# The order of TensorE's work inside an expert tile: all four inner groups, two outer ones, the turning of the next rows, the last two outer ones

## The chip, the core and the metric

The kernel runs on one core of one Trainium2 chip. The metric is the device time of one execution in microseconds (us); lower is better. Of several runs the median is given.

## What is computed

A gated cross-attention block followed by a gated mixture of experts, for 8 batches of 512 tokens of width 256. The change lies wholly in the mixture of experts, which is this part of the reference (the rest is cut):

```python
logits = x_flat @ router_w + router_b            # 4096 rows of 256, 8 experts
probs = jax.nn.softmax(logits, axis=-1)
top_w, top_idx = jax.lax.top_k(probs, TOP_K)     # TOP_K = 2
comb = jnp.sum(top_w[..., None] * jax.nn.one_hot(top_idx, E, dtype=x.dtype), axis=1)
for e in range(E):
    h = jax.nn.gelu(x_flat @ expert_up[e].T, approximate=False)   # 256 -> 1024
    out_e = h @ expert_down[e].T                                  # 1024 -> 256
    output = output + comb[:, e:e + 1] * out_e
```

## The kernel before, in words

The attention of the eight batches comes first. Each token's normalised row is scattered by an indirect DMA into a DRAM table `routed`, once for each of its two experts, so that every expert finds its rows in one piece. Then comes the expert stage. It goes over the eight experts, and for each over tiles of 256 rows (`TILE`); how many tiles an expert has is counted on the chip, and each engine loops over its own copy of the count. With the data of these runs there are 36 tiles: tiles 0 and 1 belong to expert 0 and are written out ahead of the loops (in `few_last`), the other 34 run in the loops of `expert`.

Each engine has its own program and they meet at semaphores. A tile has these steps, named here as in the code:

- `transpose_x` (TensorE, line 1277): four transposes turn the 256 rows in `xe` so that the width lies on the partitions. It is done one tile ahead, for tile T + 1. ScalarE copies the result as rounded fp32 (`high_x`, line 784), VectorE makes the rest (`low_x`, line 1863); both go to `xet_r`.
- `up(T, par, p, bank)` (TensorE): an inner group. It makes 256 of the 1024 hidden values for the 256 rows: 12 matmuls of 128x256, with the weights `up_r` held in the array and `xet_r` moving. They are 12 because each product is built of three fp32r products (`three`, high by high, low by high, high by low). The PSUM banks of the four groups are `UPB = [0, 1, 2, 6]`.
- `gelus` (ScalarE, lines 789 and 790) and `low_h` (VectorE, line 1868) turn the bank into the high and the low part of `hr_r`.
- `down(T, par, p, DOWN)` (TensorE): an outer group, 12 matmuls of 128x256 with `hr_r` held in the array and `dn_r` moving, added up over the four groups in banks 3 and 4. The first one also waits until VectorE has read the sum of the tile before (`y_done`, line 1291).
- VectorE scales the sum by the gate (line 1928), and GpSimd adds it to the output rows by two indirect DMAs (line 2105).

All matmuls of both kinds are recorded at line 837, the helper `mm`; they are told apart by their tiles (`xet_r,up_r` is inner, `dn_r,hr_r` is outer). In the first tile of experts 1 to 6, and in tile 1, ScalarE and VectorE also split the weights of the next expert (lines 799 and 1872), one part after each of the four groups.

TensorE's order is written out by hand in `tile`: inner 0, 1, 2, outer 0, inner 3, outer 1, the transposes, outer 2, outer 3. Tile 0 does not use `tile`. It has its own order in `few_last`: inner 0 and 1 amid the end of the attention, later inner 2 and 3, a small matmul in `count_rows`, outer 0 and 1, the transposes, outer 2 and 3. Its inner groups use banks 6, 7, 6, 7.

Of the kernel before, what the change touches and what calls it, by code (L numbers as in the profile page):

```python
# [109 lines left out]
def xattn_moe(nc, t):  # L110
# [3 lines left out]
    with ExitStack() as ctx:  # L114
# [145 lines left out]
        UPB = [0, 1, 2, 6]  # L260
        DOWN = [ps[:, 3 + half, 0:D] for half in range(2)]
# [573 lines left out]
        def _(pe):  # L835
            def mm(o, a, b_, start, stop):
                return pe.matmul(o, a, b_, start=start, stop=stop, skip_group_check=True)  # L837

            def three(o, a_h, a_l, b_h, b_l, parts):

                n = 0
                for k in parts:
                    for x_, y_ in ((a_h, b_h), (a_l, b_h), (a_h, b_l)):
                        ins = mm(o, x_(k), y_(k), n == 0, n == 3 * len(parts) - 1)
                        n += 1
                return ins
# [384 lines left out]
            def few_last(w, w_end):  # L1231
# [31 lines left out]
                down(0, 0, 2, DOWN)  # L1263
                down(0, 0, 3, DOWN)
                tile(1, 0)

            def count_rows():
# [3 lines left out]
            def transpose_x(n, src=None):  # L1271
                pe.wait_ge(s["x_dma"], 16 * n + 16)
                pe.wait_ge(s["xt_lo"], n + 1)
                rows = xe[:, :, :] if not isinstance(n, int) or n >= EARLY else xe_early[:, 2 * n:2 * n + 2, :]
                for k in range(KD):
                    for h in range(2):
                        ins = pe.transpose(ps[:, 5, k * TILE + h * P:k * TILE + (h + 1) * P], rows[:, h, k * P:(k + 1) * P], ident[:, :])  # L1277
                ins.then_inc(s["xt_full"], 1)

            def up(T, par, p, bank):  # L1280
                pe.wait_ge(s["act_f"], 4 * T + p + (1 if bank == UPB[p] else 3))
                for c in range(2 * p, 2 * p + 2):
                    ins = three(ps[:, bank, (c % 2) * TILE:(c % 2 + 1) * TILE],
                                lambda k: up_r[par][:, 0, k, c * P:(c + 1) * P], lambda k: up_r[par][:, 1, k, c * P:(c + 1) * P],
                                lambda k: xet[:, 0, k, :], lambda k: xet[:, 1, k, :], range(KD))
                ins.then_inc(s["up_full"], 1)

            def down(T, par, p, halves):
                pe.wait_ge(s["h_lo"], 4 * T + p + 1)
                if p == 0:  # L1290
                    pe.wait_ge(s["y_done"], T + 1)
                for half in range(2):
                    n_ = 0
                    for c in range(2):
                        hs = slice(c * TILE + half * P, c * TILE + (half + 1) * P)
                        for a, b_ in ((0, 0), (1, 0), (0, 1)):
                            ins = mm(halves[half], hr[:, a, p, hs], dn_r[par][:, b_, 2 * p + c, :],
                                     p == 0 and n_ == 0, p == 3 and n_ == 5)
                            n_ += 1
                ins.then_inc(s["down_done"], 1)  # L1300

            def tile(T, par):
                pe.wait_ge(s["xt_lo"], T + 2)
                for p in range(3):
                    up(T, par, p, UPB[p])
                down(T, par, 0, DOWN)
                up(T, par, 3, UPB[3])
                down(T, par, 1, DOWN)
                transpose_x(T + 1)
                down(T, par, 2, DOWN)  # L1310
                down(T, par, 3, DOWN)
# [6 lines left out]
            def expert(e, par):  # L1318
                n = pe.value_load(tiles_i[0:1, bass.ds(e, 1)], min_val=1, max_val=TOK // TILE)
                base_ = pe.value_load(tiles_i[0:1, bass.ds(e + E, 1)], min_val=0, max_val=2 * TOK // TILE + E + EARLY)  # L1320
                wait_reg(pe, s["w_lo"], 4 * e + 4)
                with pe.Fori(0, n) as i:
                    tile(pe.snap(base_ + i), par)
# [862 lines left out]
```

## Time and profile before

| | |
|---|---|
| median of 3 runs | 708.58 us (708.39 to 708.97) |
| the profiled execution's own time | 711.91 us |
| its span, first to last instruction | 710.1 us |
| TensorE matmul busy in the span | 640.4 us, 90% |
| mean granted TensorE clock | 0.966 of full speed |
| expert tiles | 36, of 96 matmuls of 128x256 and 4 transposes each |

The span lies 1.8 us under the profiled execution's own time, and that time is 3.3 us (0.5%) above the median. In the pages and the trace, PE is a matmul of TensorE and PEld a weight load, DVE is VectorE, ACT is ScalarE, POOL is GpSimd and SP is the engine that issues most DMAs. Matmuls are pipelined: the duration of one is far longer than the distance to the next one's start, so the pace is read from starts.

### The profile page before, as it was taken

Reading aid. Unit: us, or ns where it says so; the run is one execution under the profiler, and the core shown is the slowest. Engines: PE = TensorE matmul, PEld = TensorE weight load, DVE = VectorE, ACT = ScalarE, POOL = GpSimd, SP = SyncE. Lnnn points to the kernel's source line nnn. Section 1 sums busy time; section 2 is a strip of 40 time slices with the busy share of each in tenths; the row PEclk is TensorE's granted clock in tenths of the full one; section 3 lists DMA queues with packets and bytes.
Section 4 is the critical chain, followed back from the end, with each engine's and each line's share of the span. In section 5 each row is a group of like instructions: output and inputs, shape, how many; then the busy total and the mean of one; then the engine's idle time right before and its main releaser. Section 6 shows DMA issues by size and latency. Waiting matters only on the chain.

```text
span 710.1 us, 15340 instructions
## 1 busy us (share of the span) xinstructions
PE 640.4 (90%) x5119; PEld 578.7 (81%) x5120; DVE 412.3 (58%) x1024; ACT 348.8 (49%) x625; POOL 223.8 (32%) x180
## 2 busy tenths in 40 slices
PE   2688999989899676799999999999999999999993
PEld 1556667666566476799999999999999999999993
DVE  5757988889889887545436363363363363333331
ACT  4346747546565523554436363554363454444440
POOL 2500032424424427772313131313232222223231
PEclk9989999989999887999999999999999999999997
DMA  7441323324236216476325353335262323232232
GB/s 238 123 160 33 108 56 124 123 69 148 83 105 193 78 67 218 125 212 177 54 42 154 63 156 58 45 65 145 46 163 47 46 46 46 47 45 50 42 53 23
DMA packets 74255, 68.81 MB, mean 97 GB/s; under 512 B 27120, under 2 KB 68592, under 8 KB 74224
## 3 DMA queue, kind: packets, MB, share of 16 engines
q1 hardware_dynamic: 51616, 33.97, 17.1%
q0 software_dynamic: 14736, 21.90, 16.1%
q10 hardware_dynamic: 7872, 12.58, 5.3%
q8 instruction: 12, 0.20, 0.1%
q14 instruction: 19, 0.16, 0.1%
HBM read 39.85 MB, written 25.56 MB: 92 GB/s over the span
## 4 chain that ended last, share of the span: by engine, by line
PE 65%; DVE 17%; issue 7%; POOL 4%; ACT 3%; DMA 2%; DVEq 1%; POOLq 0%; SPq 0%; ACTq 0%
PE ps L837 61%; DVE st L1352 2%; DVE MX L1687 2%; PE ps L1277 2%; PE ps L899 2%; POOL routed L2047 2%; DMA raw<-in_mask 1%; DVE OT_r L1715 1%; DVE lg L1536 1%; POOL out_rows L2056 1%; DVE x L1724 1%; POOL routed L1995 1%; ACT xn L539 1%; ACT prob L686 1%; DVE mv L1355 1%
## 5 line engine op out<-in xcount | busy, mean ns | idle before, releaser
L837 PE MATMUL ps<-dn_r,hr_r 128*128 128x256 f32 x1728 | 222.5, 281 | 0.0
L837 PE MATMUL ps<-xet_r,up_r 128*128 128x256 f32 x1728 | 215.0, 281 | 5.4 <-issue 4.9
L837 PEld LDWEIGHTS ps<-xet_r,up_r 128*128 128x128 f32 x1728 | 207.2, 191 | 7.2 <-issue 6.7
L837 PEld LDWEIGHTS ps<-dn_r,hr_r 128*128 128x128 f32 x1728 | 209.5, 188 | 0.0
L2105 POOL DMA_INDIRECT out_rows<-ye,meta x68 | 106.9, 1572 | 280.6 <-DVE ye L1928 261.0
L1868 DVE TENSOR_TENSOR hr_r<-hf,hr_r 128x512 fp32r<-128x512 f32 x144 | 99.6, 692 | 157.1 <-ACT hf L790 157.0
L789 ACT ACTIVATE hr_r<-ps 128x512 fp32r<-128x512 f32 x144 | 86.6, 601 | 192.6 <-PE ps L837 192.5
L790 ACT ACTIVATE hf<-ps 128x512 f32<-128x512 f32 x144 | 86.2, 599 | 0.0
L1995 POOL DMA_INDIRECT routed<-pay,slot_i x56 | 54.4, 971 | 66.3 <-DVEq L1588 51.1
L1928 DVE TENSOR_SCALAR ye<-ps,meta 128x256 f32<-128x256 f32 x68 | 29.8, 480 | 53.2 <-PE ps L837 49.7
L837 PE MATMUL ps<-KD_r,qb_r 128*128 128x512 f32 x192 | 53.1, 416 | 5.0 <-issue 2.9
L837 PEld LDWEIGHTS ps<-KD_r,qb_r 128*128 128x128 f32 x192 | 35.1, 195 | 18.7 <-issue 8.4
L1987 POOL TENSOR_TENSOR xres<-xres,gbo_b 128x1024 f32<-128x1024 f32 x7 | 17.2, 2459 | 93.2 <-DMA xres<-in_x 92.9
L1687 DVE TENSOR_REDUCE MX<-ps 128x8 f32<-128x512 f32 x64 | 40.9, 678 | 0.7 <-PE ps L837 0.3
L1863 DVE TENSOR_TENSOR xet_r<-ps,xet_r 128x512 fp32r<-128x512 f32 x37 | 25.6, 691 | 19.4 <-ACT xet_r L784 19.2
L837 PE MATMUL ps<-wo_r,OT_r 128*128 128x256 f32 x192 | 29.0, 307 | 6.5 <-ACT prob L686 4.6
L837 PEld LDWEIGHTS ps<-wo_r,OT_r 128*128 128x128 f32 x192 | 26.4, 210 | 10.2 <-ACT prob L686 6.0
L686 ACT ACTIVATE prob<-ps 128x512 f32<-128x512 f32 x64 | 32.2, 628 | 4.7 <-PE ps L837 4.3
L784 ACT ACTIVATE xet_r<-ps 128x512 fp32r<-128x512 f32 x37 | 22.4, 605 | 24.3 <-PE ps L1277 24.3
L837 PEld LDWEIGHTS ps<-xt_r,wq_r 128*128 128x128 f32 x96 | 18.6, 201 | 14.1 <-issue 10.4
L837 PE MATMUL ps<-xt_r,wq_r 128*128 128x512 f32 x96 | 25.6, 419 | 3.1 <-DVE xt_r L1458 2.1
L539 ACT ACTIVATE xn<-xin,nw 128x256 f32<-128x256 f32 x36 | 18.7, 590 | 15.9 <-DVE nw L1375 15.8
(186 smaller groups left out, 664.4 us busy)
## 6 DMA issues: line engine op xcount, KB each, us to landing
xe<-routed SPq DMA_DIRECT2D x35, 265.0 KB, 2.8
up_raw<-in_up ACTq DMA_DIRECT2D x6, 1024.0 KB, 6.2
dn_raw<-in_down ACTq DMA_DIRECT2D x6, 1024.0 KB, 8.8
xin<-in_x SPq DMA_DIRECT2D x10, 512.0 KB, 3.5
out_rows<-x SPq DMA_DIRECT2D x8, 512.0 KB, 6.0
xres<-in_x SPq DMA_DIRECT2D x7, 512.0 KB, 5.2
ctv_r<-ct_r SPq DMA_DIRECT2D x16, 128.0 KB
up_raw<-in_up SPq DMA_DIRECT2D x2, 1024.0 KB, 6.1
```

The source lines that it names most:

```text
L539: ins = nc.scalar.activation(dst[:, q, 0:D], x_[:, q, :], ACT.Identity, scale=nw[:, 1, k, q:q + 1], bias=nw[:, 4, k, q:q + 1])
L686: nc.scalar.activation(prob[:, m, p, :], ps[:, w.bank(item), :], ACT.Exp, scale=SCALE).then_inc(free[w.bank(item)], 1)
L784: nc.scalar.activation(xet[:, 0, :, :], ps[:, 5, :].rearrange("p (k n) -> p k n", k=2), ACT.Copy).then_inc(s["xt_hi"], 1)
L789: nc.scalar.activation(hr[:, 0, p, :], ps[:, bank, :], ACT.Gelu)
L790: nc.scalar.activation(hf[:, p, :], ps[:, bank, :], ACT.Gelu).then_inc(s["act_f"], 1)
L837: return pe.matmul(o, a, b_, start=start, stop=stop, skip_group_check=True)
L1687: v.tensor_reduce(MX[:, q, :].rearrange("p (g r) -> p g r", r=32)[:, :, 2 * m:2 * m + 2], bank.rearrange("p (g x n) -> p g x n", g=4, x=2) ...
L1863: v.tensor_tensor(xet[:, 1, :, :], ps[:, 5, :].rearrange("p (k n) -> p k n", k=2), xet[:, 0, :, :].bitcast(F32), ALU.subtract).then_inc(s[ ...
L1868: v.tensor_tensor(hr[:, 1, p, :], hf[:, p, :], hr[:, 0, p, :].bitcast(F32), ALU.subtract).then_inc(s["h_lo"], 1)
L1928: ins = v.tensor_scalar(ye[:, half, :], ps[:, 3 + half, 0:D], meta[:, half, bass.ds(e + 1, 1)], None, ALU.mult)
L1995: pool.indirect_dma_start(routed, bass.IndirectOffsetOnAxis(ap=slot_i[:, slots, j, q:q + 1], axis=0), src[:, q, :], None).then_inc(s["scat ...
L2105: pool.indirect_dma_start(out, bass.IndirectOffsetOnAxis(ap=meta[:, half, 0:1].bitcast(I32), axis=0), ye[:, half, :], None, compute_op=ALU ...
```

## The change

In `tile`, inner group 3 moves ahead of outer group 0. Nothing else changes: the same instructions, the same waits in each group, the same banks.

```diff
@@ -1301,11 +1301,10 @@
             def tile(T, par):
                 pe.wait_ge(s["xt_lo"], T + 2)
-                for p in range(3):
+                for p in range(4):
                     up(T, par, p, UPB[p])
-                down(T, par, 0, DOWN)
-                up(T, par, 3, UPB[3])
-                down(T, par, 1, DOWN)
+                for p in range(2):
+                    down(T, par, p, DOWN)
                 transpose_x(T + 1)
                 down(T, par, 2, DOWN)
                 down(T, par, 3, DOWN)
```

On TensorE, in the loop over an expert's tiles, from inner group 2 to the transposes, before the change (`REGISTER_ALU` is the queue working out the value that is waited for):

```order
L837 MATMUL ps<-xet_r,up_r 128x256 [waits act_f]
L837 MATMUL ps<-xet_r,up_r 128x256 x11
L1291 REGISTER_ALU [waits h_lo]
L837 MATMUL ps<-dn_r,hr_r 128x256 [waits y_done]
L837 MATMUL ps<-dn_r,hr_r 128x256 x11
L1281 REGISTER_ALU
L837 MATMUL ps<-xet_r,up_r 128x256 [waits act_f]
L837 MATMUL ps<-xet_r,up_r 128x256 x11
L837 MATMUL ps<-dn_r,hr_r 128x256 [waits h_lo]
L837 MATMUL ps<-dn_r,hr_r 128x256 x11
L1272 ISA
L1277 MATMUL ps<-fixed,xe 128x128 [waits xt_lo,x_dma]
```

The same place with the change:

```order
L837 MATMUL ps<-xet_r,up_r 128x256 [waits act_f]
L837 MATMUL ps<-xet_r,up_r 128x256 x11
L1281 REGISTER_ALU
L837 MATMUL ps<-xet_r,up_r 128x256 [waits act_f]
L837 MATMUL ps<-xet_r,up_r 128x256 x11
L1291 REGISTER_ALU [waits h_lo]
L837 MATMUL ps<-dn_r,hr_r 128x256 [waits y_done]
L837 MATMUL ps<-dn_r,hr_r 128x256 x11
L837 MATMUL ps<-dn_r,hr_r 128x256 [waits h_lo]
L837 MATMUL ps<-dn_r,hr_r 128x256 x11
L1272 ISA
L1277 MATMUL ps<-fixed,xe 128x128 [waits xt_lo,x_dma]
```

The 12 matmuls of inner group 3 now stand ahead of the two waits of outer group 0, and outer groups 0 and 1 follow one another. The other engines' programs are unchanged.

## Rows read from the trace of the kernel before

**Rows 1.** The page: TensorE's share, and the two costliest groups of instructions.
```profile
PE 640.4 (90%) x5119; PEld 578.7 (81%) x5120; DVE 412.3 (58%) x1024; ACT 348.8 (49%) x625; POOL 223.8 (32%) x180
...
L837 PE MATMUL ps<-dn_r,hr_r 128*128 128x256 f32 x1728 | 222.5, 281 | 0.0
L837 PE MATMUL ps<-xet_r,up_r 128*128 128x256 f32 x1728 | 215.0, 281 | 5.4 <-issue 4.9
```

**Rows 2.** Busy times by stretch, the 32 tiles that follow one another.
```profile
core 0: us, PE busy (x) PEld busy (x) DVE busy (x) ACT busy (x) POOL busy (x), PEclk, DMA share, GB/s
...
325.33:695.30 369.97, 368.54 (x3178) 367.34 (x3177) 160.68 (x243) 174.42 (x307) 100.41 (x64) 1.00 0.37 75
```

**Rows 3.** Timeline of PE, one tile: start, length (us), count at the end.
```profile
418.82 4.26 PE L837 MATMUL ps<-xet_r,up_r 128*128 128x256 f32 x36
422.91 1.53 PE L837 MATMUL ps<-dn_r,hr_r 128*128 128x256 f32 x12
424.27 1.58 PE L837 MATMUL ps<-xet_r,up_r 128*128 128x256 f32 x12
425.69 1.58 PE L837 MATMUL ps<-dn_r,hr_r 128*128 128x256 f32 x12
427.11 0.60 PE L1277 MATMUL ps<-fixed,xe 128*128 128x128 f32 x4
427.46 3.08 PE L837 MATMUL ps<-dn_r,hr_r 128*128 128x256 f32 x24
430.37 4.26 PE L837 MATMUL ps<-xet_r,up_r 128*128 128x256 f32 x36
```

**Rows 4.** Timeline of all engines in that tile: the other engines, outer 2 and 3.
```profile
419.33 0.88 DVE L1928 TENSOR_SCALAR ye<-ps,meta 128x256 f32<-128x256 f32 x2 [0.84 <-PE ps L837]
...
421.51 0.69 DVE L1868 TENSOR_TENSOR hr_r<-hf,hr_r 128x512 fp32r<-128x512 f32 x1 [1.31 <-ACT hf L790]
...
427.78 2.75 PE L837 MATMUL ps<-dn_r,hr_r 128*128 128x256 f32 x22
...
428.37 0.69 DVE L1863 TENSOR_TENSOR xet_r<-ps,xet_r 128x512 fp32r<-128x512 f32 x1 [0.67 <-ACT xet_r L784]
```

**Rows 5.** Timeline of PE, tile 0: inner groups 0 and 1; the end of 3, outer 0 and 1.
```profile
256.68 3.07 PE L837 MATMUL ps<-xet_r,up_r 128*128 128x256 f32 x24
...
276.20 0.62 PE L837 MATMUL ps<-xet_r,up_r 128*128 128x256 f32 x4
276.66 0.18 PE L837 MATMUL ps<-Rb,onesb 128*128 128x8 bf16 x1
...
276.70 3.08 PE L837 MATMUL ps<-dn_r,hr_r 128*128 128x256 f32 x24
279.61 0.60 PE L1277 MATMUL ps<-fixed,xe_early 128*128 128x128 f32 x4
```

**Rows 6.** Timeline of PE, tile 2 and the transposes of tile 3.
```profile
299.62 5.97 PE L837 MATMUL ps<-xet_r,up_r 128*128 128x256 f32 x36 [3.55 <-issue]
305.42 1.53 PE L837 MATMUL ps<-dn_r,hr_r 128*128 128x256 f32 x12
306.78 1.58 PE L837 MATMUL ps<-xet_r,up_r 128*128 128x256 f32 x12
308.20 1.58 PE L837 MATMUL ps<-dn_r,hr_r 128*128 128x256 f32 x12
...
322.01 0.66 PE L1277 MATMUL ps<-fixed,xe 128*128 128x128 f32 x4 [0.26 <-DMA xe<-routed]
```

**Rows 7.** Timeline at the end of expert 2's first tile, which also splits weights.
```profile
382.81 0.68 DVE L1863 TENSOR_TENSOR xet_r<-ps,xet_r 128x512 fp32r<-128x512 f32 x1
...
383.72 2.47 PEld L837 LDWEIGHTS ps<-xet_r,up_r 128*128 128x128 f32 x21
```

**Rows 8.** Timeline at the start of tile 1, where TensorE waited for VectorE.
```profile
282.58 0.69 DVE L1863 TENSOR_TENSOR xet_r<-ps,xet_r 128x512 fp32r<-128x512 f32 x1 [0.17 <-DVE tiles_i L1906]
...
283.33 2.35 PEld L837 LDWEIGHTS ps<-xet_r,up_r 128*128 128x128 f32 x20 [0.49 <-DVE xet_r L1863]
```

## The prediction

> **What bounds the kernel now.** I read the page first: TensorE is busy 90% of the span, and the two dearest groups are the inner and the outer matmuls of the expert tiles, 1728 of each, with next to no idle time before them [rows 1]. Then the busy times by stretch: over the 32 tiles that run without a break TensorE is busy 368.54 of 369.97 us at a granted clock of 1.00, the 2.4 GHz level, while VectorE and ScalarE work less than half of it [rows 2]. So in this stretch the time is the number of TensorE's matmuls times their pace. A wait that the new order removes is worth something only if there is one; a change of pace is worth its full length.
>
> Next the timeline of one tile, for both. A tile goes from 418.82 to 430.37, 11.55 us [rows 3]. Outer group 0 starts at 422.91. It waits for VectorE's low part of hidden group 0, which is done at 421.51 + 0.69 = 422.20, and for the read-out of the tile before, done at 419.33 + 0.88 = 420.21 [rows 3, 4]. Both are early, by 0.7 and 2.7 us. The next tile's rows are ready at 428.37 + 0.69 = 429.06, and it starts at 430.37. No group waits.
>
> The **pace** is what I did not expect. The reader should divide the distances between starts [rows 3]:
> - inner 0 to 2: 422.91 - 418.82 = 4.09 us for 36, 113.6 ns each;
> - outer 0: 1.36 us for 12, 113.3 ns;
> - inner 3: 1.42 us for 12, 118.3 ns;
> - outer 1: 1.42 us for 12, 118.3 ns;
> - outer 2 and 3: 430.37 - 427.46 = 2.91 us for 24, 121 ns.
>
> In the last one the first two steps behind the transposes take 427.78 - 427.46 = 0.32 us; the other 22 take 430.37 - 427.78 = 2.59 us, 118 ns [rows 3, 4]. So TensorE has two paces at one granted clock, some 4.5 ns apart. The first 48 matmuls of a tile are fast, the last 48 slow. The turn comes at inner group 3, and all the tiles of the stretch that I went through show it.
>
> **What sets the pace?** Three rows of other tiles narrow it. (a) Not which operands are read: tile 0 runs inner groups 0 and 1 with the same weights in 3.07 us for 24, as long a block as the slow pair outer 2 and 3 (3.08 us), and its outer 0 and 1 take 279.61 - 276.70 = 2.91 us, the slow figure, though outer 0 is fast everywhere else [rows 3, 5]. Both stand right behind short matmuls. (b) Not the kind of group either: the last four matmuls of inner 3 in tile 0 take 276.66 - 276.20 = 0.46 us, 115 ns, near the fast pace [rows 5]. (c) Not the time since the fast pace began: tile 2 spends 5.80 us on its first 36, much of it at the low clock, and still turns at inner 3: outer 0 takes 1.36 us, inner 3 takes 1.42 us [rows 6]. I read the pace as a state of the pipeline of weight loads and matmuls that the predecessors set. Short matmuls and transposes set the slow one. The switch from outer to inner at a tile's start sets the fast one, and the switch from outer 0 to inner 3 in mid-tile sets the slow one. Inner to inner (0 to 1 to 2), inner to outer (2 to 0, 3 to 1) and outer to outer (2 to 3) have kept what there was. This is a reading of the rows, not a known mechanism.
>
> **The change, part by part.**
> 1. Removed: the switch from outer 0 to inner 3. If it alone caused the turn, inner 3 stays fast behind inner 2, and outer 0 and 1 stay fast behind it; the transposes then set the slow pace for outer 2 and 3 as now. Two groups of 12 go from 1.42 to 1.36 us: 2 x 0.06 = 0.12 us a tile. The rows are rounded to 0.01, so it lies between 0.10 and 0.14; I take 0.115, as the plateau paces (113.3 and 118) give 24 x 4.7 = 0.113.
> 2. How many tiles: the 32 of the stretch [rows 2]. Tiles 1 to 3 also use the new order, but each ends in a wait for something else: the loops start 3.55 us after tile 1 whatever TensorE does, and the transposes in the next tile wait for a DMA [rows 6]. I cost them at zero; if one passed its gain on, it would be 0.1 us. 32 x 0.115 = 3.7 us.
> 3. Tiles that also split weights: five of the 32. There ScalarE's row of work runs without a gap and sets when the next rows are ready. In expert 2's first tile VectorE is done at 382.81 + 0.68 = 383.49 and the next load starts at 383.72, a margin of 0.23 us [rows 7]. At tile 1, where TensorE really waited, 0.06 us lay between the two (283.27 to 283.33) [rows 8]. So 0.17 us can be taken away before a wait appears, more than 0.115. I take 0.1 us off the total for the few hundredths that the queue may need.
> 4. Outer 0 moves back by 1.36 us: its two waits, 0.7 and 2.7 us early, become earlier still, worth nothing. Inner 3 moves forward by 1.36 us; bank 6 was read by ScalarE in the tile before, so it waits for nothing. Hidden group 3 is ready sooner for outer 3, which did not wait. The transposes, the DMAs of rows and gates, and both indirect DMAs of each tile hang on the transposes and on outer 3, which keep their places: nothing. The short pauses between experts lie behind outer 3 and stay.
>
> Sum: -3.7 + 0.1 = -3.6 us. On the profiled execution, 711.9 - 3.6 = 708.3; its time is 3.3 us above the median of the runs, and I give the forecast on the median: 708.6 - 3.6 = **705.0 us**, own range 704.3 to 705.7.
>
> A rule that speaks against any effect: the Trainium skill, TensorE: Matmul & The Clock Gate, section Back-to-back issue gap, gives the isolated spacing of matmuls at full clock as N / 2.4 + 2.5 ns, a function of the columns alone. For 256 columns that is an estimate of 109 ns at any place of the tile, and order would be free. The trace shows 113 and 118 ns for one shape. The same section says that with a weight load before each matmul the spacing is set by both, pipelined; what one load more or less in step does is what the two paces may show.
>
> **The rivals.**
> - *No effect.* The turn hangs on the place in the tile (after 48 matmuls from its start), and the new order only renames which groups are slow. For it: the turn falls exactly behind 48 in each of the tiles, also in tile 2. Against it: tile 0 has the slow pace from its very first group [rows 5]. The pure spacing rule above ends here too. 708.6 us.
> - *Half of it.* Not the start of inner 3 but the end of an outer group turns the pace. Then inner 3 and outer 0 are fast, outer 1 slow: 0.06 us a tile, -1.9 us, 706.7. For it: the rows can't tell the end of outer 0 from the start of inner 3. Against it: outer 2 to outer 3 changes nothing, though that is within the slow pace.
> - *Slower.* Inner 3 itself turns the pace, by its bank 6 instead of the next in order, and the state lasts until the next tile. Now outer 0 stands behind it and becomes slow as well: 12 matmuls from 1.36 to 1.42 us, 32 x 0.06 = +1.9 us, 710.5 us. It decides as soon as the first matmul of inner 3 behind inner 2 takes 118 ns. For it: each of the turns to slow in the stretch coincides with this group. Against it: tile 0's inner groups in banks 6 and 7 ran at both paces (24 slow, the last four near the fast one) [rows 5].
> - *More.* The transposes only preserve the slow pace and don't set it; then outer 2 and 3 are fast too, 22 x 4.5 ns = 0.10 us a tile, 3.2 us more, 701.8. Against it: in tile 0 a short matmul alone turned it.
>
> **How the numbers follow.** Forecast case 0.40, half 0.11, more 0.07, no effect 0.25, slower 0.17. A measurement of this kernel tells about 0.2% (1.4 us) from no change. Faster by over 0.2%: 0.40 + 0.11 + 0.07 = 0.58; within: 0.25; slower: 0.17. The range goes from 704.2, under the forecast case's own range, over the half and the zero case to 710.5, the price of the slower one; it leaves out the 0.07 of the case "more" and a small part of either end.
>
> **What would show it.** In the timeline after the change a tile should read: 48 inner matmuls in 5.44 us (rather than 5.50), 24 outer ones in 2.72 us (rather than 2.78 or 2.83), the transposes, 24 in 2.91 us as now; a tile 11.44 us long instead of 11.55. If the 24 outer ones take 2.78, it is the half case; if inner 3 starts at 118 ns and outer 0 follows at 118, the slower one; if the tile stays at 11.55 with the turn after 48, no effect. A wait of TensorE for `xet_r` at the end of a tile that splits weights would show step 3 wrong. I am wrong altogether if the pace depends on something outside TensorE's order.

## The result, and the profile after the change

The changed kernel takes 707.03 us (median of 9 runs) against 708.97 us for the kernel before (9 runs). The ratio is 0.9959, 95% interval 0.9945 to 0.9973: 2.9 us less, between 1.9 and 3.9. The two medians alone differ by 1.9 us. The forecast was 705.0 us, 3.6 us less than 708.6. The gain measured agrees with it within the interval; the time itself lies 2.0 us above it, outside the range of the forecast case (up to 705.7) and inside the wide one (up to 710.5). By whole times alone the half case, 1.9 us less, would do as well. What tells the cases apart is the timeline of a tile. The profiled execution took 708.35 us, its span is 706.6 us (before: 711.91 and 710.1).

The stretch that held the 32 tiles in a row, from inner 0 of the first to outer 2 of the last, seen in the busy times by stretch of the changed kernel:

```profile
core 0: us, PE busy (x) PEld busy (x) DVE busy (x) ACT busy (x) POOL busy (x), PEclk, DMA share, GB/s
324.78:691.57 366.79, 365.35 (x3179) 364.15 (x3177) 160.85 (x243) 174.47 (x307) 100.41 (x64) 1.00 0.38 76
```

It is 366.79 us long where it was 369.97 [rows 2]: 3.18 us of the span's 3.5 us went here. The other engines did the same work, the granted clock is 1.00 again. TensorE is busy for 3.19 us less with the same matmuls, so it is no wait that has gone; they run closer together.

The page's two groups stand at 215.0 and 208.1 us of busy time where they had 222.5 and 215.0 [rows 1]:

```profile
L837 PE MATMUL ps<-dn_r,hr_r 128*128 128x256 f32 x1728 | 215.0, 280 | 0.0
L837 PE MATMUL ps<-xet_r,up_r 128*128 128x256 f32 x1728 | 208.1, 281 | 5.4 <-issue 4.9
```

That is 14.4 us less, far more than was gained, so these two figures must not be read as the gain. A group's busy time runs on to the end of the last matmul of each block, about 0.16 us beyond the next one's start, where the other group is already being counted. Each of the 35 tiles with the new order has one block less of either kind, which alone makes some 5.7 us a group; about 3 us in all are left for the pace.

One tile in the timeline of PE (start, length in us, count at the end), which answers to the tile of before [rows 3]:

```profile
428.86 5.62 PE L837 MATMUL ps<-xet_r,up_r 128*128 128x256 f32 x48
434.31 2.89 PE L837 MATMUL ps<-dn_r,hr_r 128*128 128x256 f32 x24
437.04 0.60 PE L1277 MATMUL ps<-fixed,xe 128*128 128x128 f32 x4
437.39 3.07 PE L837 MATMUL ps<-dn_r,hr_r 128*128 128x256 f32 x24
440.30 0.97 PE L837 MATMUL ps<-xet_r,up_r 128*128 128x256 f32 x7
```

All 48 inner matmuls take 434.31 - 428.86 = 5.45 us, 113.5 ns each, with inner 3 in step. Outer 0 and 1 take 437.04 - 434.31 = 2.73 us, 113.8 ns. Outer 2 and 3, behind the transposes, take 2.91 us, as before. The tile is 440.30 - 428.86 = 11.44 us long; it was 11.55.

One tile of the 32 did not get shorter. It is the second of expert 6, behind the tile that splits the next weights:

```profile
573.43 2.89 PE L837 MATMUL ps<-dn_r,hr_r 128*128 128x256 f32 x24
576.16 0.60 PE L1277 MATMUL ps<-fixed,xe 128*128 128x128 f32 x4
576.51 3.08 PE L837 MATMUL ps<-dn_r,hr_r 128*128 128x256 f32 x24
579.42 5.83 PE L837 MATMUL ps<-xet_r,up_r 128*128 128x256 f32 x48
585.08 2.99 PE L837 MATMUL ps<-dn_r,hr_r 128*128 128x256 f32 x24
587.91 0.60 PE L1277 MATMUL ps<-fixed,xe 128*128 128x128 f32 x4
588.26 3.07 PE L837 MATMUL ps<-dn_r,hr_r 128*128 128x256 f32 x24
591.17 1.08 PE L837 MATMUL ps<-xet_r,up_r 128*128 128x256 f32 x8
```

Its inner groups take 585.08 - 579.42 = 5.66 us, 118 ns a matmul, and it is 11.75 us long: slow from its first matmul, 0.31 us lost. The timeline of VectorE just ahead of it shows how late its rows came. Below it stand the last weight load of outer 3 and the first of inner 0, here and at the start of the tile shown above, where the rows were early:

```profile
578.51 0.68 DVE L1862 TENSOR_TENSOR xet_r<-ps,xet_r 128x512 fp32r<-128x512 f32 x1
...
579.19 0.19 PEld L837 LDWEIGHTS ps<-dn_r,hr_r 128*128 128x128 f32 x1
579.32 0.19 PEld L837 LDWEIGHTS ps<-xet_r,up_r 128*128 128x128 f32 x1
...
428.62 0.19 PEld L837 LDWEIGHTS ps<-dn_r,hr_r 128*128 128x128 f32 x1
428.74 0.19 PEld L837 LDWEIGHTS ps<-xet_r,up_r 128*128 128x128 f32 x1
```

The rows were ready at 579.19, 0.13 us before the first load; in the like place before, that margin was 0.23 us [rows 7]. The load came 0.13 us behind the one before it, where 0.12 is usual: it had to wait, if only by some 0.01 us. The matmuls were not late, but the turn to the fast pace was missed. The same 0.13 us stands ahead of all six tiles of the stretch that follow one with a weight split, and the other five did find the fast pace. So the late rows do not decide it alone.

### The profile page after: what moved, and what is told of

The parts are those of the page before. It is cut to its first block, busy times and chain, and to the rows that moved or that the text cites. A ratio compares the mean times of both kernels' runs of the same rounds, so it can differ in the third digit from the quotient of the medians.

```text
span 706.6 us, 15340 instructions
## 1 busy us (share of the span) xinstructions
PE 636.4 (90%) x5119; PEld 575.9 (82%) x5120; DVE 412.1 (58%) x1024; ACT 348.7 (49%) x625; POOL 225.3 (32%) x180
## 4 chain that ended last, share of the span: by engine, by line
PE 67%; DVE 19%; issue 6%; ACT 2%; DMA 2%; POOL 1%; DVEq 1%; POOLq 0%; SPq 0%; ACTq 0%
PE ps L837 63%; DVE MX L1686 3%; DVE st L1351 2%; PE ps L1277 2%; PE ps L899 2%; DMA raw<-in_mask 1%; DVE lg L1535 1%; DVE OT_r L1714 1%; DVE x L1723 1%; ACT prob L686 1%; POOL routed L1994 1%; DVE att L1709 1%; ACT xn L539 1%; DVE mv L1354 1%; DVE xt_r L1457 1%
## 5 line engine op out<-in xcount | busy, mean ns | idle before, releaser
L837 PE MATMUL ps<-dn_r,hr_r 128*128 128x256 f32 x1728 | 215.0, 280 | 0.0
L837 PE MATMUL ps<-xet_r,up_r 128*128 128x256 f32 x1728 | 208.1, 281 | 5.4 <-issue 4.9
L837 PEld LDWEIGHTS ps<-xet_r,up_r 128*128 128x128 f32 x1728 | 203.7, 191 | 7.2 <-issue 6.8
L837 PEld LDWEIGHTS ps<-dn_r,hr_r 128*128 128x128 f32 x1728 | 205.1, 188 | 0.0
```

## The experiments

In all of them only TensorE's order within `tile` was edited, unless said otherwise; diffs are against the changed kernel. `(0,)` and `(1,)` stand for the first and the second 6 matmuls of a group. The measure is the length of a tile that splits no weights and has no pause between experts, from the trace, where it repeats to 0.01 us; a run's whole time scatters by 0.2% and more.

**Two switches from outer to inner in mid-tile.**

```diff
-                for p in range(4):
+                for p in range(3):
                     up(T, par, p, UPB[p])
-                for p in range(2):
-                    down(T, par, p, DOWN)
+                down(T, par, 0, DOWN, (0,))
+                up(T, par, 3, UPB[3], (0,))
+                down(T, par, 0, DOWN, (1,))
+                up(T, par, 3, UPB[3], (1,))
+                down(T, par, 1, DOWN)
```

> Order in a tile: inner 0, 1, 2, first half of outer 0 (6 matmuls), first half of inner 3 (6), second half of outer 0 (6), second half of inner 3 (6), outer 1, transposes, outer 2, outer 3. Two switches from outer to inner in mid-tile. Theory (each such switch turns the pace over, from fast to slow and from slow to fast): the first half of inner 3 and the second half of outer 0 slow (118 ns), the rest up to the transposes fast (113 ns); tile 11.45 + 12 x 0.0045 = 11.50 us. Rival A (such a switch in mid-tile always sets the slow pace): everything from the first half of inner 3 to the transposes slow, 30 matmuls, 11.45 + 0.135 = 11.58 us. Rival B (only the place behind 48 matmuls had mattered): 42 fast or 48 fast regardless of the switches, 11.45 to 11.56 with the turn not at a switch.

Measured: 11.52 us a tile; the whole kernel took 710.24 us in one run, and the kernel before 709.56 in the one beside it. The timeline of PE in this run:

```profile
526.75 0.85 PE L837 MATMUL ps<-dn_r,hr_r 128*128 128x256 f32 x6
527.43 0.87 PE L837 MATMUL ps<-xet_r,up_r 128*128 128x256 f32 x6
528.14 0.87 PE L837 MATMUL ps<-dn_r,hr_r 128*128 128x256 f32 x6
528.85 0.86 PE L837 MATMUL ps<-xet_r,up_r 128*128 128x256 f32 x6
529.54 1.53 PE L837 MATMUL ps<-dn_r,hr_r 128*128 128x256 f32 x12
530.91 0.60 PE L1277 MATMUL ps<-fixed,xe 128*128 128x128 f32 x4
```

From start to start: 0.68, 0.71, 0.71, 0.69 us for six each, then 1.37 for twelve. The first switch turned the pace to slow, the second turned it back. The 0.02 us over the expectation are the longer steps at the switches. Both rivals fall. The first switch has a wait behind it and no signal ahead of it, the second a signal ahead and no wait behind, so neither of the two is needed for a turn.

**A short matmul early, and the same one late.** The matmul is one of 128x8 in bf16 whose result is not used.

```diff
+            def short():
+                mm(ps[:, 7, 0:8], onesb[:, :], onesb[:, 0:8], True, True)
```

It was called between inner 0 and 1 in one kernel, and between outer 2 and 3 in the other.

> The changed order with one added short matmul (128x8 bf16, result unused, bank 7) between inner 0 and inner 1 of each tile of the loops. Theory (a short matmul sets the slow pace, which lasts until a switch from outer to inner): inner 1 to 3, outer 0 and 1 take 118 ns a matmul, 60 x 0.0045 = 0.27 us, and the short matmul itself about 0.12 us (in tile 0 it takes 0.04 and makes the next step 0.20 instead of 0.12): tile 11.45 + 0.39 = 11.84 us. Rival (it costs only itself): 11.57 us.

> The changed order with the same short matmul between outer 2 and outer 3, where the pace is slow anyway. Both theories: only its own cost, about 0.12 us, tile 11.57 us. It is the price to take off the run with the short matmul early. The next tile's inner 0 should still find the fast pace.

Measured: 11.84 and 11.57 us a tile, both as the theory has it (718.25 and 712.88 us in one run each). PE with the short matmul early, in a tile that follows a pause between experts, whose first steps are 0.1 us longer for that, and below it with the short matmul late:

```profile
514.02 1.63 PE L837 MATMUL ps<-xet_r,up_r 128*128 128x256 f32 x12
515.50 0.18 PE L837 MATMUL ps<-onesb 128*128 128x8 bf16 x1
515.53 4.49 PE L837 MATMUL ps<-xet_r,up_r 128*128 128x256 f32 x36
519.86 3.00 PE L837 MATMUL ps<-dn_r,hr_r 128*128 128x256 f32 x24
522.69 0.60 PE L1277 MATMUL ps<-fixed,xe 128*128 128x128 f32 x4
...
532.84 1.66 PE L837 MATMUL ps<-dn_r,hr_r 128*128 128x256 f32 x12
534.35 0.18 PE L837 MATMUL ps<-onesb 128*128 128x8 bf16 x1
534.38 1.66 PE L837 MATMUL ps<-dn_r,hr_r 128*128 128x256 f32 x12
535.88 0.28 PE L837 MATMUL ps<-xet_r,up_r 128*128 128x256 f32 x1
```

A matmul of almost no work costs 0.12 us where the pace is slow anyway and 0.39 us where it was fast: 36 inner ones now take 4.33 us and 24 outer ones 2.83. One more thing showed in the late kernel: the first tiles of experts 3, 5 and 7, behind a pause of TensorE, and one behind a tile that splits weights ran slow throughout, four in all; in the early kernel the first tile of expert 3 did. So the turn at a tile's start is not certain.

**The transposes shortly ahead of a switch.** Three kernels. The first:

```diff
-                for p in range(4):
+                for p in range(3):
                     up(T, par, p, UPB[p])
-                for p in range(2):
-                    down(T, par, p, DOWN)
+                down(T, par, 0, DOWN)
                 transpose_x(T + 1)
+                down(T, par, 1, DOWN, (0,))
+                up(T, par, 3, UPB[3])
+                down(T, par, 1, DOWN, (1,))
```

> Order in a tile: inner 0, 1, 2, outer 0, transposes, first half of outer 1, inner 3, second half of outer 1, outer 2, outer 3. The transposes (which set the slow pace) are soon followed by a switch from outer to inner. Theory (the switch turns slow to fast): only the 6 matmuls behind the transposes are slow instead of 24, tile 11.45 - 0.08 = 11.37 us. Rival (a switch in mid-tile sets the slow pace, only the one at a tile's start the fast one): 42 matmuls slow, 11.45 + 0.08 = 11.53 us. In both, the first tile of expert 1 waits longer for the rows that it turns, some 2 us once, since its transposes come earlier.

Measured: 722.74 us in one run, 11.57 us a tile. Both numbers of the expectation missed, but the timeline says why:

```profile
561.51 0.95 PE L837 MATMUL ps<-dn_r,hr_r 128*128 128x256 f32 x6
562.30 1.54 PE L837 MATMUL ps<-xet_r,up_r 128*128 128x256 f32 x12
563.67 3.75 PE L837 MATMUL ps<-dn_r,hr_r 128*128 128x256 f32 x30
567.26 4.26 PE L837 MATMUL ps<-xet_r,up_r 128*128 128x256 f32 x36
```

Inner 3 takes 1.37 us, fast: the switch in mid-tile did turn slow to fast. But the 30 behind it take 3.59 us, not 3.40. Their starts show 17 fast steps, two that are longer by 0.14 us together, where outer 3 stood for its hidden group, and 11 of 118 ns behind that short stall. The larger loss is elsewhere. Tiles that split weights became 12.3 us long, because their next rows came late:

```profile
383.91 0.60 ACT L789 ACTIVATE hr_r<-ps 128x512 fp32r<-128x512 f32 x1 [0.73 <-PE ps L837]
...
387.12 0.68 DVE L1869 TENSOR_TENSOR xet_r<-ps,xet_r 128x512 fp32r<-128x512 f32 x1
...
387.93 1.24 PEld L837 LDWEIGHTS ps<-xet_r,up_r 128*128 128x128 f32 x10 [0.68 <-issue]
387.94 1.32 PE L837 MATMUL ps<-xet_r,up_r 128*128 128x256 f32 x9 [0.48 <-DVE xet_r L1869]
```

Inner 3 now came so late that ScalarE stood 0.73 us for it, its row of work ended later, and TensorE waited for the rows. They were ready at 387.12 + 0.68 = 387.80 and the load started at 387.93: a plain wait leaves 0.13 us between the two, the very margin of the changed kernel. The six tiles ahead of a pause between experts grew by as much, from 12.05 to 12.8 and from 11.66 to 12.4 us; why is open.

The second kernel leaves 24 matmuls between inner 3 and outer 3, the third uses that order for experts 2 to 7 only, so that expert 1's late rows cost nothing:

```diff
-                for p in range(4):
+                for p in range(3):
                     up(T, par, p, UPB[p])
-                for p in range(2):
-                    down(T, par, p, DOWN)
+                down(T, par, 0, DOWN, (0,))
                 transpose_x(T + 1)
-                down(T, par, 2, DOWN)
-                down(T, par, 3, DOWN)
+                down(T, par, 0, DOWN, (1,))
+                up(T, par, 3, UPB[3])
+                for p in range(1, 4):
+                    down(T, par, p, DOWN)
```

> Order in a tile: inner 0, 1, 2, first half of outer 0, transposes, second half of outer 0, inner 3, outer 1, 2, 3. Theory: the transposes set the slow pace for 6 matmuls, the switch to inner 3 sets the fast one, and the wait of outer 3 for its hidden group that the run with the transposes in outer 1 had is gone, as 24 matmuls (2.7 us) lie between: tile 11.45 - 18 x 0.0045 = 11.37 us, 2.2 us less than the changed kernel over the 27 tiles that split no weights. The transposes of expert 1's first tile now wait for their rows some 3 us longer, once, which takes all of it back: about level with the changed kernel or up to 1 us behind. Rival (the gain of the switch needs what stood there before): tile 11.5 us or more.

> The order of the run before (transposes between the halves of outer 0, then inner 3) for experts 2 to 7 alone; tiles of experts 0 and 1 in the changed order. Theory: 11.37 us for the tiles of experts 2 to 7 that split no weights, no longer wait at tile 4, so about 24 x 0.08 = 1.9 us under the changed kernel and 4.5 to 5 us under the kernel before. Rival: level with the changed kernel.

Measured: 11.56 us a tile in both, not 11.37. The whole times are 1.0212 of the kernel before (1.0187 to 1.0237) and 1.0002 (0.9988 to 1.0016). The second is so slow for a reason ahead of the 32 tiles: there its transposes waited 5.6 us for rows in its profile, 1.0 us in that of the kernel before. PE in the third:

```profile
532.43 4.41 PE L837 MATMUL ps<-xet_r,up_r 128*128 128x256 f32 x36
536.67 0.87 PE L837 MATMUL ps<-dn_r,hr_r 128*128 128x256 f32 x6
537.38 0.60 PE L1277 MATMUL ps<-fixed,xe 128*128 128x128 f32 x4
537.74 0.96 PE L837 MATMUL ps<-dn_r,hr_r 128*128 128x256 f32 x6
538.53 1.54 PE L837 MATMUL ps<-xet_r,up_r 128*128 128x256 f32 x12
539.91 4.25 PE L837 MATMUL ps<-dn_r,hr_r 128*128 128x256 f32 x36
```

Inner 3 is fast (1.38 us), outer 1 to 3 are fast (543.99 - 539.91 = 4.08 us for 36). No stall any more. But the *next* tile's inner 0 to 2 are slow, 4.24 us for 36. It came to the switch at the tile's start at the fast pace, and the switch turned it to slow. I had expected the switch at a tile's start to set the fast pace whatever stood before. It does there what it does in mid-tile: it turns the pace over, as long as the matmuls follow without a pause. Behind a pause it can come out either way: of the six experts' first tiles in the second kernel that came from the fast pace, four turned to slow and two stayed fast. In the stall of the first kernel lies the counter-proof: there the tile ended slow, and the next inner groups took 4.09 us, fast.

**The transposes as late as the next rows allow.**

```diff
                 for p in range(2):
                     down(T, par, p, DOWN)
+                down(T, par, 2, DOWN, (0,))
                 transpose_x(T + 1)
-                down(T, par, 2, DOWN)
+                down(T, par, 2, DOWN, (1,))
                 down(T, par, 3, DOWN)
```

> The changed order with the transposes put between the two halves of outer 2 instead of ahead of it. Theory (the transposes set the slow pace, and it lasts until the next tile's inner 0): 6 more matmuls stay fast, 6 x 0.0045 = 0.03 us a tile, 11.42 instead of 11.45 us, 0.9 us over 32 tiles, if the next rows are still ready in time (they are 1.3 us early in a tile that splits no weights, and lose 0.7). Rival (it does not matter where the transposes stand, the end of the tile is slow anyway): 11.45 us.

Measured: 11.42 us a tile, as expected; 706.38 us, ratio 0.9953 (0.9935 to 0.9971). PE in such a tile:

```profile
530.90 5.62 PE L837 MATMUL ps<-xet_r,up_r 128*128 128x256 f32 x48
536.35 3.57 PE L837 MATMUL ps<-dn_r,hr_r 128*128 128x256 f32 x30
539.76 0.60 PE L1277 MATMUL ps<-fixed,xe 128*128 128x128 f32 x4
540.11 2.37 PE L837 MATMUL ps<-dn_r,hr_r 128*128 128x256 f32 x18
542.32 0.85 PE L837 MATMUL ps<-xet_r,up_r 128*128 128x256 f32 x6
```

Four tiles, three of them among the 32, were slow throughout and ate the gain: two behind tiles that split weights, two at an expert's start.

**The changed kernel twice more**, beside the others.

> The changed kernel once more, beside the others on one chip: tile 11.45 us, about 3 us under the kernel before; whether one tile again stays at the slow pace throughout (11.75 us), as the tile at 579 us did, shows how steady the turn at a tile's start is.

> The changed kernel once more, beside the two runs before on one chip: about 3 us under the kernel before, one or two tiles slow throughout, always the one behind a tile that splits weights.

Measured: 706.21 us, ratio 0.9953 (0.9933 to 0.9972), and 706.14 us, ratio 0.9932 (0.9909 to 0.9955). Tiles of 11.45 us. In the first profile two tiles kept the 118 ns throughout, both behind a tile that splits weights; in the second none did. The kernel before had none in its 32, at the same places. With one in the first profile of the changed kernel that is three in three profiles.

**The next rows sooner.** ScalarE and VectorE make them ahead of the fourth weight part; alone, and together with the later transposes.

```diff
                 for p in range(4):
                     gelus(T, p, UPB[p])
+                    if p == 3:
+                        high_x(T + 1)
                     if split:
...
-                high_x(T + 1)
...
                         low_h(T, p)
+                        if p == 3:
+                            low_x(T + 1)
                         if split:
                             low_part(e, par, p)
-                    low_x(T + 1)
```

> The changed kernel with one more edit on ScalarE and VectorE: in a tile that splits weights, the next rows' high and low parts come ahead of the fourth weight part instead of behind it. Theory (behind such a tile inner 0 sometimes misses the fast pace, because the next rows come so late that TensorE's queue is nearly dry): with the rows ready some 1.2 us sooner no tile stays slow throughout; each one that did cost 0.30 us, one to two a run, so 0.3 to 0.6 us under the changed kernel, and tiles that split weights are 11.45 us as well. Rival (the miss is chance or comes from the pause between experts alone): slow tiles as often as in the changed kernel.

> The edit of the run before together with the transposes between the halves of outer 2. Theory: tile 11.42 us in the stretch and no slow tile: 0.9 us under the run before, about 1.3 under the changed kernel. Rival: as the run with the transposes in outer 2 alone, where four tiles were slow throughout.

Measured: alone 708.56 us, ratio 0.9964 (0.9949 to 0.9979), no gain over the changed kernel of the same chip (0.9932; its median is 2.4 us lower, though the intervals overlap). In its profile all six tiles behind one that splits weights are fast. That fits the theory and proves little, as in one profile of the changed kernel all six were fast too. And two tiles at an expert's start, behind TensorE's pause, are slow, which had been fast in the changed kernel's profiles. PE at one of the two:

```profile
370.95 5.92 PE L838 MATMUL ps<-xet_r,up_r 128*128 128x256 f32 x48 [0.44 <-issue]
376.71 2.99 PE L838 MATMUL ps<-dn_r,hr_r 128*128 128x256 f32 x24
```

Together: 703.97 us, ratio 0.9903 (0.9880 to 0.9925), tiles of 11.42 us, none slow. It is the fastest kernel of the study. Its advantage over the changed kernel of the same chip is 2.2 us in the medians, but the two intervals overlap (0.9909 to 0.9955 for the other). The traces say how much of it is the tiles. This is the time from the start of the first of the 32 to the start of the last:

| | tiles that missed the turn | us |
|---|---|---|
| kernel before | 0 | 361.33 |
| changed kernel, three profiles | 1, 2, 0 | 358.26, 358.62, 357.99 |
| transposes later | 3 | 358.13 |
| next rows sooner | 2 | 358.50 |
| both | 0 | 357.06 |

Between the changed kernel without a miss and the last one lie 0.9 us, the 31 times 0.03 us of the tile; a miss costs 0.3. What else there is in the medians does not come from these tiles. Whole runs differ ahead of them: in the three profiles of the changed kernel the first of the 32 starts at 324.78, 321.10 and 323.63 us.

## Why the prediction came out as it did

- *What bounds the kernel, the two paces, 32 tiles*: held. Nothing but the pace of the matmuls changed.
- *Step 1*, two groups of 12 from slow to fast, 0.115 us a tile: held, 0.11 measured (11.55 to 11.44). This was the forecast case; "half", "no effect" and "slower" would have shown 2.78 us for the 24 outer ones, a turn behind 48, or an inner 3 at 118 ns, and the tile shows none of these. "More" is out too: outer 2 and 3 stayed at 2.91 us. The order with the short matmul early shows directly that one such matmul sets the slow pace.
- *Step 2*, the sum: 32 tiles by 0.11 is 3.5 us, and one tile that stayed slow gave 0.3 back. That is the 3.2 us of the stretch. The forecast of 3.6 us lies inside the measured 1.9 to 3.9. That the span fell by 3.5 us, still nearer to it, is luck: 0.3 us of that came from outside the stretch.
- *Step 3*, tiles that split weights: missed. They did shorten by the same 0.11 us. But the step took the 0.06 us at tile 1 for what a wait leaves between rows and load, and so saw 0.17 us to spare. In the loops a wait leaves 0.13 us, as the order with the transposes in outer 1 shows, so only 0.10 us could be taken and the change took all of it: the weight loads there waited by 0.01 to 0.02 us. In itself that cost hardly more than these hundredths. But the turn to the fast pace was now missed at times, at 0.3 us for each miss, three misses in three profiles, where the sum had 0.1 us in all. That the thin margin is the cause is likely and not proven. Over all traces 4 of 22 such tile starts missed the turn, and 2 of 263 where the rows were early; but the run with the rows sooner missed it behind pauses.
- *The reading of what sets the pace*: its first half held (short matmuls and transposes set the slow one; inner to inner, inner to outer and outer to outer keep it). Its second half was wrong. I wrote that the switch at a tile's start sets the fast pace and the one in mid-tile the slow one. The runs show one rule for both, as long as no pause lies between: the switch from outer to inner turns the pace over. In the kernels before and after every tile reaches its start slow, thanks to the transposes. There both readings say the same, so it is luck that the error did not touch this forecast. It cost the orders with the transposes soonest all their expected gain.
- *Step 4*, nothing else moves: held, but for the loads of step 3.
- *The rule for isolated matmuls, by which only the columns count* (the Trainium skill, TensorE: Matmul & The Clock Gate, Back-to-back issue gap; an estimate of 109 ns for 256 columns): by it nothing would have changed. The measured steps, 113.3 and 118 ns for one shape at one clock, differ from it and decide.

## What to carry to other kernels

When an engine is busy all the time, divide starts by counts for each group before you call the order free: identical instructions may run at more than one pace, and 4% of pace on the engine that bounds was here the whole effect. Put short matmuls and transposes where the fewest long ones follow until the pace turns back, and count the switches that turn it as well, since two of them can undo each other. And treat a thin margin ahead of the bounding engine as a possible cost, even if its matmuls never start late.

## What the runs showed of the hardware

At a granted clock of 1.00, streams of weight load and 128x256 fp32r matmul settle at 113.3 ns or at about 118 ns a pair and stay there for dozens of matmuls. From fast to slow went: a matmul of 128x8 (32 of the 34 tiles of the loops; one was slow already, and in one, at the low clock of 213 ns a step, the fast pace followed when the clock rose), four fp32 transposes (every tile), and a stall of outer 3 that made two steps 0.14 us longer together. Over in both directions went the switch from a group with `hr_r` held to one with `up_r` held: fast to slow in the kernel before, in the one with two switches and at the tile starts of the order with the transposes soonest; slow to fast at the tile starts of the kernels before and after.

Counted over all thirteen traces from tile 1 on, at full clock, with a step of over 0.135 us across the switch called a pause:

| switch from outer to inner | fast to slow | slow to fast | no turn |
|---|---|---|---|
| in mid-tile | 70 | 131 | 0 |
| tile start, no pause, rows early | 37 | 261 | 2, stayed slow |
| tile start, no pause, rows 0.13 us ahead of the load | 0 | 18 | 4, stayed slow |
| tile start behind a pause | 11 | 76 | 9 stayed slow, 11 fast |

The switch the other way, from `up_r` to `hr_r`, turned nothing. The pace is not tied to the bank (inner 3 in bank 6 ran at both) nor to the operands (each group ran at both), and neither a wait nor a signal is needed to turn it. What in the pipeline of loads and matmuls holds this state stays open. The Trainium skill (TensorE: Matmul & The Clock Gate, the table at its head) says that TensorE's queue has a partial reorder window that pulls weight loads ahead of matmuls in flight; no run here shows whether the state lies in it.
